# Memory attention: the weighted sum of fetched rows on TensorE instead of VectorE

### Which function is being tuned?

```python
def _L1_ffn_ref(x, Wq_pk, pk_keys, Wq, keys_table, values_table, Wo):
    ...
    q = (x @ Wq).reshape(b, n, HEADS, DIM) * DIM ** (-0.5)
    kv_scores, indices = _pk(x, Wq_pk, pk_keys)      # 16 best of 64 x 64 rows, softmax
    offsets = jnp.arange(HEADS, dtype=indices.dtype) * NUM_KV
    ind = indices + offsets[None, None, :, None]
    k = jnp.einsum('bnhk,bnhkd->bnhd', kv_scores, keys_table[ind])
    v = jnp.einsum('bnhk,bnhkd->bnhd', kv_scores, values_table[ind])
    sim = jnp.einsum('bihd,bjhd->bhij', q, k)
    ...
    attn = jax.nn.softmax(sim, axis=-1)              # causal
    out = jnp.einsum('bhij,bjhd->bhid', attn, v)
    ...
    return out @ Wo
```

### What does the change do?

The 16 fetched rows of a head are no longer weighted and added by VectorE. ScalarE makes 16 diagonal matrices of a head's weights (the identity times a weight for each partition), two heads deep, and TensorE sums diagonal times rows over 16 matmuls in one bank of PSUM, `p_kv`. VectorE copies the result to `kv`. A slot is now freed by TensorE (`rows_used`), and the next sum waits for that copy (`kv_ready`). The turned probabilities go through one bank instead of two, in two parts, each copied before the next is written; the turned input tiles go through `p_s`. `square` and `keys_in` now lie in `match`.

```diff
@@ -1571,7 +1571,6 @@
     LOW = -3.0e38
     with ExitStack() as ctx:
         m = Memory(nc, ctx, "mem")
-        keys_in = m.sb("keys_in", [K1, 2, HEADS * DK])
         wpk = m.sb("wpk", [C, 4, 128])
         wq = m.sb("wq", [C, 4, 128])
         wo = m.sb("wo", [128, 4, C])
@@ -1583,7 +1582,6 @@
         head_off = m.sb("head_off", [Q, HEADS])
         pause = m.sb("pause", [Q, 1])
         xn = m.sb("xn", [P, NT, C])
-        square = m.sb("square", [P, NT, C])
         stat = m.sb("stat", [P, 5, NT])
         xt = m.sb("xt", [C, WQ])
         qpk = m.sb("qpk", [128, 4, WQ])
@@ -1601,12 +1599,15 @@
         best_at = m.sb("best_at", [Q, HEADS, TOP], U32)
         best_no = m.sb("best_no", [Q, HEADS, TOP])
         match = m.sb("match", [Q, HEADS * TOP, n_c])
+        square = ap(match, 0, P, 0, [[C, NT], [1, C]])
+        keys_in = ap(match, 0, K1, 0, [[HEADS * DK, 2], [1, HEADS * DK]])
         rows_f = m.sb("rows_f", [Q, HEADS, TOP])
         expo = m.sb("expo", [Q, HEADS, TOP])
         esum = m.sb("esum", [Q, HEADS])
         rows = m.sb("rows", [Q, NQ, HEADS, TOP], U32)
         share = m.sb("share", [Q, NQ, HEADS, TOP])
         got = m.sb("got", [Q, SLOTS, TOP, 2 * C])
+        diag = m.sb("diag", [Q, 2, TOP, Q])
         kv = m.sb("kv", [Q, NQ, 2, HEADS, C])
         probs = m.sb("probs", [Q, 2, WQ])
         top = m.sb("top", [Q, NQ, HEADS])
@@ -1616,11 +1617,12 @@
         ot = m.sb("ot", [128, 4, Q])
         result = m.sb("result", [C, W])
         p_s = m.ps("p_s", [128, 4 * BANK])
-        p_t = m.ps("p_t", [128, 2 * BANK])
+        p_t = m.ps("p_t", [128, BANK])
+        p_kv = m.ps("p_kv", [Q, BANK])
         p_o = m.ps("p_o", [Q, BANK])
         p_x = m.ps("p_x", [128, BANK])
         names = ("loaded made ready_c keys_turned var_ready root_ready xn_ready xt_done xt_ready proj_done proj_copied "
-                 "x_done x_read fin_diff fin_exp rows_ready sums_done kat_ready s_done neg_done exp_done turned_done "
+                 "x_done x_read fin_diff fin_exp rows_ready share_ready diag_ready rows_used kv_summed kv_ready kat_ready s_done neg_done exp_done turned_done "
                  "slots_taken result_ready turned_copied pv_done o_ready ot_done ot_ready chain_c chain_b").split()
         s = {n: m.sem(n) for n in names}
         got_in = [m.sem(f"got_in{k}") for k in range(SLOTS)]
@@ -1631,7 +1633,7 @@
 
         @block.sync
         def _(sp):
-            sp.dma_start(keys_in[:], pk_keys.rearrange("p k h d -> k p (h d)")).then_inc(s["loaded"], 16)
+            sp.dma_start(keys_in, pk_keys.rearrange("p k h d -> k p (h d)")).then_inc(s["loaded"], 16)
             sp.dma_start(wpk[:].rearrange("p a n -> p (a n)"), w_pk).then_inc(s["loaded"], 16)
             sp.dma_start(wq[:].rearrange("p a n -> p (a n)"), w_q).then_inc(s["loaded"], 16)
             sp.dma_start(wo[:], w_o.rearrange("(a p) n -> p a n", p=128)).then_inc(s["loaded"], 16)
@@ -1645,12 +1647,12 @@
 
             pool.affine_select(out=causal[:], in_=causal[:], compare_op=ALU.is_ge, fill=-1e30, base=0,
                                pattern=[[-1, Q]], channel_multiplier=1).then_inc(s["made"], 1)
-            pool.sem_inc(s["sums_done"], SLOTS)
+            pool.sem_inc(s["rows_used"], SLOTS)
             with pool.Fori(0, batches) as b:
                 for t in range(NQ):
                     pool.wait_ge(s["rows_ready"], b * NQ + t + 1)
                     for h in range(HEADS):
-                        pool.wait_ge(s["sums_done"], (b * NQ + t) * HEADS + h + 1)
+                        pool.wait_ge(s["rows_used"], (b * NQ + t) * HEADS + h + 1)
                         pool.sem_inc(s["slots_taken"], 1)
                         for k in range(TOP):
                             pool.indirect_dma_start(got[:, h % SLOTS, k, :], None, table,
@@ -1698,15 +1700,32 @@
             def turn(b, t, h):
                 it = b * NQ + t
                 pe.wait_ge(s["exp_done"], it * HEADS + h + 1)
-                pe.wait_ge(s["turned_copied"], it * HEADS + h + 1)
-                for k in range(t + 1):
-                    c0 = (k // 4) * BANK + (k % 4) * Q
-                    last = pe.transpose(p_t[0:Q, c0:c0 + Q], probs[:, h % 2, k * Q:(k + 1) * Q], ident[0:Q, 0:Q])
-                last.then_inc(s["turned_done"], 1)
+                for part in range(2):
+                    pe.wait_ge(s["turned_copied"], (it * HEADS + h) * 2 + part + 2)
+                    ks = range(4) if part == 0 else range(4, NQ)
+                    if t < ks[0]:
+                        pe.sem_inc(s["turned_done"], 1)
+                        continue
+                    for k in ks:
+                        if k <= t:
+                            last = pe.transpose(p_t[0:Q, (k % 4) * Q:(k % 4 + 1) * Q], probs[:, h % 2, k * Q:(k + 1) * Q],
+                                                ident[0:Q, 0:Q])
+                    last.then_inc(s["turned_done"], 1)
+
+            def sum_rows(b, t, h):
+
+
+                it = b * NQ + t
+                pe.wait_ge(got_in[h % SLOTS], (it * (HEADS // SLOTS) + h // SLOTS + 1) * 16 * TOP)
+                pe.wait_ge(s["diag_ready"], it * HEADS + h + 1)
+                pe.wait_ge(s["kv_ready"], it * HEADS + h + 1)
+                for k in range(TOP):
+                    last = pe.matmul(p_kv[:, 0:2 * C], diag[:, h % 2, k, :], got[:, h % SLOTS, k, :], start=(k == 0), stop=(k == TOP - 1))
+                last.then_inc(s["rows_used"], 1)
 
             def weigh(b, t, h):
                 it = b * NQ + t
-                pe.wait_ge(s["turned_copied"], it * HEADS + h + 2)
+                pe.wait_ge(s["turned_copied"], (it * HEADS + h) * 2 + 4)
                 if h == 0:
                     pe.wait_ge(s["o_ready"], it + 1)
                 for k in range(t + 1):
@@ -1714,12 +1733,14 @@
                                      start=(k == 0), stop=(k == t))
                 last.then_inc(s["pv_done"], 1)
 
-            def attend(b, t, next_tile):
+            def attend(b, t, next_tile, sum_tile):
 
                 it = b * NQ + t
                 pe.wait_ge(s["kat_ready"], it + 1)
                 scores(b, t, 0)
                 for h in range(HEADS):
+                    if sum_tile is not None:
+                        sum_rows(b, sum_tile, h)
                     if h + 1 < HEADS:
                         scores(b, t, h + 1)
                     turn(b, t, h)
@@ -1752,13 +1773,13 @@
 
             def prepare(b):
                 pe.wait_ge(s["xn_ready"], b + 1)
-                turn_tiles(pe, p_t, xn, ident).then_inc(s["xt_done"], 1)
+                turn_tiles(pe, p_s, xn, ident).then_inc(s["xt_done"], 1)
                 pe.wait_ge(s["xt_ready"], b + 1)
                 project(b, 0)
 
             def turn_keys(b, t):
                 x_bank(b)
-                pe.wait_ge(s["sums_done"], (b * NQ + t + 1) * HEADS + SLOTS)
+                pe.wait_ge(s["kv_ready"], (b * NQ + t + 1) * HEADS + 1)
                 for a in range(4):
                     last = pe.transpose(p_x[:, a * Q:(a + 1) * Q],
                                         kv[:, t, 0, 2 * a:2 * a + 2, :].rearrange("p h c -> p (h c)"), ident[0:Q, 0:Q])
@@ -1769,9 +1790,13 @@
                 project(b, 4)
                 for t in range(NQ + 1):
                     if t == 0:
-                        similarities(b, 1)
+                        for h in range(HEADS):
+                            sum_rows(b, 0, h)
+                            if h == SELECT_AFTER:
+                                similarities(b, 1)
                     else:
-                        attend(b, t - 1, t + 1 if t + 1 < NQ else 0 if t + 1 == NQ and not is_last else None)
+                        attend(b, t - 1, t + 1 if t + 1 < NQ else 0 if t + 1 == NQ and not is_last else None,
+                               t if t < NQ else None)
                     if t < NQ:
                         turn_keys(b, t)
                     if t == NQ - 2 and not is_last:
@@ -1802,6 +1827,7 @@
             dve.nop().then_inc(s["x_read"], 1)
             dve.nop().then_inc(s["ready_c"], 1)
             dve.nop().then_inc(s["o_ready"], 1)
+            dve.sem_inc(s["kv_ready"], 1)
 
             def flat(v):
                 return v.rearrange("p a b -> p (a b)")
@@ -1869,15 +1895,14 @@
                 dve.wait_ge(s["fin_exp"], it + 1)
                 link(dve.tensor_reduce(esum[:], expo[:], AX_X, ALU.add))
                 link(dve.reciprocal(esum[:], esum[:]))
-                link(dve.tensor_tensor(share[:, t, :, :], expo[:], esum[:].unsqueeze(2).to_broadcast([Q, HEADS, TOP]), ALU.mult))
-
-            def sum_rows(b, t, h, link):
-
-                dve.wait_ge(got_in[h % SLOTS], ((b * NQ + t) * (HEADS // SLOTS) + h // SLOTS + 1) * 16 * TOP)
-                g = got[:, h % SLOTS, :, :]
-                link(dve.tensor_tensor(g, g, share[:, t, h, :].unsqueeze(2).to_broadcast([Q, TOP, 2 * C]), ALU.mult))
```

(47 more changed lines are left out.)

### What does the profiler show before the change?

How to read it: one execution, slowest core, us unless ns; L and a number is a source line. 1 busy time by engine, 2 the same in 40 slices (tenths; PEclk the granted TensorE clock), 3 DMA queues, 4 the chain that set the end, 5 groups by cost and what they waited for, 6 DMA issues and landing times. The chain is left out here.

```text
span 21034.1 us, 355496 instructions
## 1 busy us (share of the span) xinstructions
PE 13617.9 (65%) x124623; PEld 6771.0 (32%) x124623; DVE 14385.8 (68%) x31279; ACT 9892.4 (47%) x13032; POOL 6833.4 (32%) x6158
## 2 busy tenths in 40 slices
PE   4999999999999999999688812223232323231313
PEld 2333333333333333333455502212121212121212
DVE  5888888888888888887455555555555555555553
ACT  2898989898988889897134400000000000000000
POOL 0000000000000000000000067777777777777776
PEclk6999999999999999999588855555555555555555
DMA  0000000000000000000000011111111111111111
GB/s 31 2 2 2 2 2 3 2 3 2 3 2 2 2 2 2 2 2 3 3 1 1 1 41 46 46 47 45 47 46 47 46 47 46 47 46 47 46 46 41
DMA packets 225703, 449.24 MB, mean 21 GB/s; under 512 B 118473, under 2 KB 119185, under 8 KB 223555
## 3 DMA queue, kind: packets, MB, share of 16 engines
q0 software_dynamic: 196608, 403.05, 7.3%
q1 hardware_dynamic: 27052, 20.03, 0.3%
HBM read 419.64 MB, written 1.52 MB: 20 GB/s over the span
## 5 line engine op out<-in xcount | busy, mean ns | idle before, releaser
L968 ACT ACTIVATE l_diff_a<-l_keys,l_qcol 128x742 f32 (+1 forms) x9856 | 8171.6, 906 | 921.2 <-PE l_p_dist L516 856.3
L799 DVE TENSOR_SCALAR l_diff_v<-l_keys,l_qcol 128x742 f32 (+1 forms) x13888 | 7494.3, 603 | 1238.7 <-PE l_p_dist L516 1066.7
L516 PE MATMUL l_p_dist<-l_diff_a,l_sel_a 128*32 128x371 f32 x39424 | 8054.8, 477 | 10.4 <-issue 9.5
L516 PE MATMUL l_p_dist<-l_diff_v,l_sel_v 128*32 128x371 f32 x55552 | 7849.0, 477 | 95.8 <-DVE l_diff_v L799 93.8
L1656 POOL DMA_INDIRECT mem_got<-in_L_ffn_table_dram,mem_rows x6144 | 6818.2, 1110 | 2008.2 <-issue 1946.7
L516 PEld LDWEIGHTS l_p_dist<-l_diff_v,l_sel_v 128*32 128x32 f32 x55552 | 2657.1, 109 | 4190.2 <-issue 3621.7
L1098 POOL IOTA moe_ids_int<- 106x56 int32 x1 | 0.2, 192 | 9932.4 <-POOLq L291 9932.4
L1878 DVE TENSOR_TENSOR mem_got<-mem_got,mem_share 128x2048 f32<-128x2048 f32 x384 | 883.3, 2300 | 3058.0 <-DMA mem_got<-in_L_ffn_table_dram,mem_rows 3043.0
L1704 PE MATMUL mem_p_t<-ident,mem_probs 128*128 128x128 f32 x1344 | 375.7, 426 | 3956.5 <-ACT mem_probs L1986 3954.7
L516 PEld LDWEIGHTS l_p_dist<-l_diff_a,l_sel_a 128*32 128x32 f32 x39424 | 2621.1, 109 | 110.4 <-issue 108.0
L1986 ACT ACTIVATE mem_probs<-mem_p_s,mem_top 128x128 f32<-128x128 f32 (+5 forms) x384 | 243.8, 635 | 4413.2 <-DVE mem_top L1888 4413.2
(11 more groups left out here) (404 smaller groups left out, 13085.7 us busy)
## 6 DMA issues: line engine op xcount, KB each, us to landing
mem_got<-in_L_ffn_table_dram,mem_rows POOLq DMA_INDIRECT x6144, 2.5
tok_windows<-in_x_dram SPq DMA_DIRECT2D x8, 1669.5 KB
tok_frames<-in_x_dram SPq DMA_DIRECT2D x8, 187.5 KB
out_dram<-H SPq DMA_DIRECT2D x1, 1484.0 KB
den_before<-den_xn SPq DMA_DIRECT2D x1, 1470.0 KB
moe_w<-in_L_ffn_W_dram SPq DMA_DIRECT2D x2, 256.0 KB
l_wq_in<-in_L_attn_wqv_w_dram SPq DMA_DIRECT2D x2, 128.0 KB
l_wv_in<-in_L_attn_wqv_w_dram SPq DMA_DIRECT2D x1, 256.0 KB
```

What stands on the lines that cost most here:

```text
L516: last = pe.matmul(p_dist[32 * g:32 * g + 32, base + half * BANK:base + half * BANK + HALF], weights, tile[:, half * HALF:(half + 1) * HAL ...
L799: dve.tensor_scalar(diff_v[:, k % V_RING, :], keys[:, h, :], qcol[:, h, pair:pair + 1], 0.0, ALU.subtract, ALU.min).then_inc(s["tiles_v"], 1)
L968: act.activation(diff_a[:, k % A_RING, :], keys[:, h, :], ACT.Relu, bias=qcol[:, h, pair:pair + 1], scale=-1.0).then_inc(s["tiles_a"], 1)
```

### How fast was the old version?

| what | value |
|---|---|
| time before, median of 3 runs | 21037.32 us (21021.87 to 21055.69) |
| profiled execution, its own time | 21036.28 us |
| its span | 21034.1 us |
| PE busy over the span | 13617.9 us (65%) |
| VectorE (DVE) busy | 14385.8 us (68%) |
| ScalarE (ACT) busy | 9892.4 us (47%) |
| GpSimd (POOL) busy | 6833.4 us (32%) |
| chain that ended last | POOL 30%, issue 9%, PE 2%, DVE 1% |

### Did it help?

Run time went down by 1.1%.

The kernel after takes 20800.22 us (median; 20797.74 to 20803.07) against 21029.6 us for the kernel before in the same comparison. The ratio is 0.9891, 95% interval 0.9874 to 0.9908: 1.1% faster. The forecast was 21420 us, slower by 1.8%.

The account below looks back on a forecast made before the run. GpSimd's issuing of fetches was taken as the bound; 369 us removed, 520 us added by waits, something off for a partly raised clock: 21420 us, range 20720 to 21680. Chances: faster 0.22, same 0.05, slower 0.73.

Parts of the forecast that it names:

- this term: GpSimd issues meeting VectorE's weighting take 1.90 us; the extra 0.96 over 384 heads, 369 us, is removed by the change.
- the batch's edge: Between batches, diagonals and sum follow the projection and turning goes in two parts, so GpSimd waits; included in the 520 us.
- the length of the sum: On TensorE, a head's 16 matmuls, two passes each at an estimated 0.31 us a pass, come to 10 us.
- a late tile: Tile from 4 on in a batch: 8 x 18 + 35 + 12, about 190 us, against 173 of GpSimd.
- the clock: TensorE's clock stays at half, 1.2 GHz, as it stood at 0.50 in a window with PE busy throughout.
- the prediction's chain: In late tiles, diagonals 4, sum 10, scores and turning 4 or so follow each other: 18 us a head.
- the 173: GpSimd's time in us for a tile, against about 190 us for a late tile's chain.
- the 520: GpSimd waiting from tile 4 on and at the batch's edge: some 65 us more a batch, 8 x 65 = 520 us.
- The other side: TensorE gets its full clock: sum 5 us, chain under GpSimd's pace, most of 369 us kept, about 20720 us; faster 0.22.

### Why was the prediction wrong?

**The main cause of the measured gain.** A multiply on VectorE, 128x2048 float32 with both inputs in SBUF, held up the fetch that GpSimd began to issue beside it, and the issues bound the stage. Taken away by the change, GpSimd's busy time falls from 6818.2 to 6359.1 us, 1.20 us for each of 384 heads. With the multiply alone taken away, and the sums left on VectorE, that busy time is 6357.3 us and the kernel takes 20549 us. With a multiply of that form put back behind the new sums, on other data, it is 6965.8 us and the kernel 21362 us. Both directions agree. The Trainium skill, "SBUF — State Buffer", section "Who interferes with whom", says that a VectorE instruction with two SBUF inputs contends with a GpSimd instruction that reads SBUF, and that a reduce does not; the traces here agree, with 1.20 us for a multiply and issues at 0.94 us throughout a 3.58 us reduce. The same section tells of a probe in which a `tensor_tensor` did not stall DMA; for this indirect issue, which takes its row numbers from a tile in SBUF, the measured 1.20 us decides.

**What the prediction had right.** It named this term, as 384 times 0.96, 369 us. The meeting of multiply and issue that it was read from was a cheap one: some 100 multiplies met an issue nearer to their own start, among them those in a row after the selection of the next rows (issues of 2.95, 2.26 and 3.04 us behind one selection), so the mean was 1.20 and the term 459 us. It also said that the batch's edge gives time back, since diagonals and sum now follow the projection and the turning goes in parts. In the kernel after, GpSimd waits there 37 us where it waited 9 on average. The edge in the timeline of the kernel after:

```profile
14367.80 10.60 PE L1770 MATMUL mem_p_s<-mem_xt,mem_wq 64*128 64x384 f32 x16 [1.01 <-issue]
...
14379.15 9.44 ACT L2032 ACTIVATE mem_diag<-ident,mem_share 128x128 f32<-128x128 f32 x32
...
14383.96 6.75 PE L1723 MATMUL mem_p_kv<-mem_got,mem_diag 128*128 128x128 f32 x32 [5.56 <-ACT mem_diag L2032]
...
14391.52 0.95 POOL L1658 DMA_INDIRECT mem_got<-in_L_ffn_table_dram,mem_rows  x1 [38.47 <-PE mem_p_kv L1723]
```

The projection starts at 14367.80 and the slot comes free at 14391.5, 23.7 us later; before, VectorE began its sum beside the projection and the slot came free 8.8 us after the projection's start (13338.88 to 13347.71 at the first edge):

```profile
13338.88 10.60 PE L1749 MATMUL mem_p_s<-mem_xt,mem_wq 64*128 64x384 f32 x16 [1.21 <-issue]
...
13347.71 2.21 POOL L1656 DMA_INDIRECT mem_got<-in_L_ffn_table_dram,mem_rows  x1 [10.44 <-DVE mem_kv L1879]
```

That is 15 us of the 28 by which the wait grew. Turning in two parts is another part: alone, on the kernel before, it doubled the waits for slots (61.5 to 133.1 us) and cost 0.4%. The rest, some 5 us an edge, was not measured by itself; the last tile's lag may be its cause.

**The step that failed: the length of the sum.** The prediction took 10 us for the 16 matmuls of a head, at 0.31 us a pass (each matmul is two passes). With that a late tile, the selection of the next rows in it, was to take 190 us against GpSimd's 173, so that the slots run out and GpSimd waits 65 us more a batch, 520 in all. Measured, a sum takes 5.9 us on average (384 sums), no slot is waited for inside a batch, and the longer waits at the edges and the longer end cost 197.5 + 23, some 220 us.

Two errors are in the 4 us. The larger one, some 3 us, is the pass. It was read from two matmuls of 256 columns that together took 2.07 us, divided by four. But such a time holds the run-out of the last pass once: the later starts in that row lie 0.43 us apart, not 0.52. And the 0.31 for half the columns is more than half of 0.52, for which the prediction gives no row. In the kernel after, the starts of two passes of 128 columns lie 0.213 us apart at the half clock and 0.112 at the full clock, and no load shows between them. By these, 32 passes at the half clock would take some 7.0 us. The smaller error, some 1 us, is the clock: the prediction held it at 0.50 (the half clock, 1.2 GHz), by a window of a round that had no sums. In the kernel after, a third of the passes run at 1.00, which makes 7.0 into 5.9, and scores and turning right behind a sum gain too. The mean granted clock of the stage is 0.65 to 0.67, against 0.50 to 0.52 before. So diagonals (4.8 us, where the prediction's chain took 4), sum, scores and turning come to some 14 us a head in a batch's last tiles, under the 20 us of GpSimd.

**The terms were also not added up.** A tile of GpSimd took some 181 us before, from its first fetch to the next tile's, so the 173 already has the 369 us off, and the 520 is a cost against that faster pace. Then 21037 - 369 + 520 is 21188 us. The forecast of 21420 is 21037 plus most of the 520, with the 369 not taken off. With both terms as measured the sum is 21037 - 459 + 220 = 20798.

**What a longer sum costs** was priced about right, by another path. With every sum run twice over, 9.4 us each, the kernel took 21152 us, slower than before by 0.5%. GpSimd's waits for slots rose from the 61.5 us before the change to 614.6, and the end by 26, together some 580 us where the prediction had 520 for 10 us. Late tiles fell behind there as it said: the last sum of a batch began 46 to 48 us after its last fetch was issued, in place of 7 to 9 in the kernel after (the first seven batches). But its tiles take 171 to 175 us and not 190: four slots hide the lag inside the batch, and the loss is paid once at the edge (84 us in place of 37), not tile by tile. That the sizes agree is in part luck.

**The other side, as the prediction told it,** was that a full clock takes the sum to 5 us and the time to 20720. The outcome lies near it, but the clock is the smaller part of the reason: two thirds of the passes still ran at the half clock. What a kernel would take whose clock never rose was not run. By the distances above a sum would be 7.0 us, an estimate; even 9.4 us cost only 351 us more than the kernel after.

### What carries over to other kernels?

When an engine's instruction stream bounds a stage, look in its row for instructions that take longer than the rest and see what runs beside them: work on an engine with time to spare can still hold the one that counts, and taking it off gave GpSimd 459 us here. Not all of it is off: in the kernel after, two multiplies in the selection of each tile's rows still hold two issues, some 550 us in all.

```profile
13356.50 6.83 DVE L1888 TENSOR_TENSOR mem_match<-mem_cand_no,mem_best_no 128x6400 f32<-128x6400 f32 x1
...
13357.63 6.51 POOL L1658 DMA_INDIRECT mem_got<-in_L_ffn_table_dram,mem_rows  x1 [0.31 <-issue]
...
13363.36 6.83 DVE L1890 TENSOR_TENSOR mem_match<-mem_match,mem_cand_row 128x6400 f32<-128x6400 f32 x1
...
13364.44 6.56 POOL L1658 DMA_INDIRECT mem_got<-in_L_ffn_table_dram,mem_rows  x1 [0.30 <-issue]
```

Price a run of matmuls by the distance between starts of passes in a long run, never by the whole time of a short one divided by its passes. Slots between two engines hide a consumer's lag until the place where production is cut off (here the batch's edge), so a longer chain is to be priced there.

### What did the runs show of the hardware?

- An issue of an indirect DMA that begins while VectorE's multiply with two SBUF inputs runs ends 0.82 us after the multiply does. In the kernel with the multiply put back behind the new sums, 13722.03 + 2.28 = 13724.31, and the issue ends at 13725.13. So it was for all 377 issues that were held in the kernel before and all 383 in that one (0.81 to 0.83 us). An issue under way when the multiply begins keeps its 0.94 us, as that at 16049.37 in the kernel before, 0.04 us ahead of the multiply. So the price depends on the moment of the meeting: 0.95 us in the kernel before where the issue starts 1.2 us into the multiply (16050.62 and 16049.41), and 2.06 us where it starts 0.1 us in (13722.13). The mean went from 1.20 to 1.58 us with a multiply of the same shape at other moments.
- With PE busy 9.3 of 10 us in a batch's last round the clock stood at 0.50, while each sum, of 6 us and mostly behind an idle gap (12.6 us before the sum at 13627.03), ended with it at 1.00.
- Weight loads of 128x128 float32, one for every pass, show no time of their own beside the passes: at the half clock starts lie 0.213 us apart with 128 columns and 0.43 with 256, and at the full clock 64 passes of 128 columns take 7.4 us. The Trainium skill, "TensorE: Matmul & The Clock Gate", section "Step-by-step: what each phase is for", says that the engine pulls a weight load ahead of matmuls in flight into a background buffer; these distances agree.
